# A stack of three dynamic depthwise filters: the identity-matmul sums of the second and third operator as 64x64 matmuls, more of them a tile, and the residual added by TensorE

## The chip, the cores and the metric

One Trainium2 chip, all eight of its cores. Each core computes two of the sixteen images with the same program and exchanges nothing with the others. The metric is the device time of the slowest core in microseconds (us), median of several runs; lower is better.

## The reference

Three "dynamic filter" operators (called ddf 0, 1 and 2 here) are applied to an image x of 64 channels and 192x192 pixels. Each one multiplies nine shifted copies of its input by a factor per channel (`cf`) and a factor per pixel (`sf`) and adds the nine products. Cut to what matters:

```
def ddf(x):                                # once with each operator's weights
    sf = normalise_over_taps(Ws @ x + bs)  # 9 spatial factors a pixel
    cf = normalise_over_taps(mlp(x.mean((2, 3))))   # 9 factors a channel
    return sum(shift(x, u, v) * cf[:, t] * sf[t] for t, (u, v) in taps)

y = x + conv3x3(leaky_relu(ddf_0(x))) + bc  # first layer, conv over 64 channels
out = y + ddf_2(relu(ddf_1(y)))             # second layer; y is the residual
```

The sums over channels (`Ws @ x`, the convolution) are in float32.

## The kernel before

The 128 partitions hold the 64 channels of the upper half of the image (96 rows) and of the lower half. A tile is 4 rows of both halves, 128x768 numbers; there are `TILES` = 24 tiles an operator, 72 an image, 144 a core. Positions (`pos`) 0 to 8 of a tile are its nine taps. The order of every engine's work is written out by hand as one loop over images, operators, tiles and positions, with semaphores between the engines.

- **TensorE (PE)**, function `step` of the block `nc.tensor`: at each position `spread_filter` (L1218) copies the tap's spatial factors to all partitions with a pair of bf16 matmuls into one of two PSUM buffers, `spread[0]` and `spread[1]`. The pair for position p waits for the product of position p-2, which frees the buffer. Behind that pair come, at set positions: `variance` (L1154), `take_high` (L1167), `take_middle` (L1174) and `filt` (L1146), which compute the filters of later tiles; in ddf 0 the convolution (`convolve`, L1261), among it `HALF_ROWS` pieces, pairs of which are four 64x64 matmuls; and in ddf 1 and 2 `accumulate`, which adds products of the tile before into the PSUM tensor `acc` with `add` (L1186): a matmul with the 128x128 identity over half a tile (384 columns, float32).
- **VectorE (DVE)**: at each position one product (L1054), image times `cf` times spread factor, 128x768. Behind position 2 it runs `normalise` (L854). In ddf 1 and 2 the product of tap 8 (`SEED`) goes straight into `acc`, onto which TensorE then adds; the other eight go to slots of `prod`. In ddf 2 the product of tap 2 (`JOINED`) goes back into the spread buffer, and a second instruction (L1081) adds the residual y to it, fetched from memory into `kept`. Hence the spread buffer of position 2 is freed by L1081.
- **GpSimd (POOL)**, L570: sums of products, 128x768, in the order of `ADDS_SHARED`. `TOTAL` is the slot `prod[par]`, where tap 0's product lies; a pair (into, tap) adds slot `tap` to slot `into`. An addition waits for the latest of the products that it touches for the first time.
- **ScalarE (ACT)**: `invert`, `round_high`, `round_middle`, `round_low` and `square` for the filters of later tiles, and `finish`, which takes the finished sum out of `acc` (L651 with Relu into `img_b` and a row sum in ddf 1, L655 into `result` in ddf 2) and signals `tile_done`.
- **SP** issues all DMAs, among them the stores of `result`.

In ddf 1 the first `EARLY` = 3 tiles are summed by GpSimd alone, while the convolution still uses `acc`; the other 21 tiles, and the 24 of ddf 2, are called shared. For a shared tile i TensorE adds at positions 1 to 4 of tile i+1 the two halves of tap 6's and of tap 7's product, and at positions 5 and 6 the two halves of GpSimd's total: six `add` matmuls. The last tile of ddf 1 has an order of its own: three additions by GpSimd (`ADDS_LAST`), two by VectorE (`last_adds`, L977), and the six `add` matmuls at once; ddf 2 can't start before its mean is known.

## Time and profile before

| | |
|---|---|
| median of 3 runs | 1629.51 us (1626.96 to 1633.19) |
| the profiled execution: its own time | 1629.89 us |
| its span, slowest core (first to last instruction) | 1628.0 us |
| spans of the eight cores | 1622.2 to 1628.0 us |
| mean granted TensorE clock of the cores | 0.970 to 0.975 of 2.4 GHz |

The shares below are of that span. "Busy" of TensorE counts a matmul from its start to its modelled end, so it says that something was in the array, not that the array was full. A group "x2" of `add` is one float32 matmul: the trace records two passes for each.

### The profile page before, as it was taken

What the parts mean: (1) busy time and instruction counts of PE and PEld (TensorE: products, weight loads), DVE (VectorE), ACT (ScalarE), POOL (GpSimd) and SP (SyncE); (2) the same over time, 40 slices, a digit from 0 to 9 for tenths busy, and PEclk for the clock granted to TensorE, in tenths of its full rate; (3) what the DMA queues carried; (4) which work ended last, traced back from release to release, by engine and by line L of the source; (5) the groups of instructions that cost most, each with busy time, mean ns of one, the idle gap of its engine ahead of it and who ended that gap; (6) DMA issues with size and microseconds to landing.
All of it is one profiled execution on the core that took longest, in us unless ns stands there. A gap on an engine that the chain in (4) does not pass through costs nothing.

```text
span 1628.0 us, 23888 instructions; the slowest of 8 cores (1622.2 to 1628.0 us)
## 1 busy us (share of the span) xinstructions
PE 1431.9 (88%) x8002; PEld 509.1 (31%) x8011; DVE 1494.3 (92%) x1834; ACT 599.5 (37%) x1664; POOL 1401.2 (86%) x790
## 2 busy tenths in 40 slices
PE   2689999988999989989888999998899998998997
PEld 1122222223333333333332222222333333333332
DVE  3599999998999988999999999999999998899996
ACT  3433333343443424444433333333333433333331
POOL 0299999979999967999889999997999996799997
PEclk9899999998999989999999999999899999899999
DMA  9522222221222234656422222222222212233332
GB/s 171 103 60 49 57 52 52 58 54 52 62 78 64 75 84 123 159 152 154 135 72 47 60 49 57 52 50 54 64 63 62 80 63 70 87 101 101 104 101 76
DMA packets 150043, 130.57 MB, mean 80 GB/s; under 512 B 44130, under 2 KB 137442, under 8 KB 149922
## 3 DMA queue, kind: packets, MB, share of 16 engines
q1 hardware_dynamic: 149922, 129.05, 30.7%
q8 instruction: 64, 1.05, 0.3%
q14 instruction: 57, 0.47, 0.1%
HBM read 50.75 MB, written 58.98 MB: 67 GB/s over the span
## 4 chain that ended last, share of the span: by engine, by line
PE 38%; DVE 28%; issue 14%; POOL 14%; DMA 2%; SPq 2%; ACT 1%; POOLq 0%; DVEq 0%; ACTq 0%
PE acc L1186 17%; POOL prod L570 14%; DVE prod L1054 13%; PE spread L1218 10%; PE acc L1261 7%; DVE spread L1054 4%; DVE acc L1054 4%; DVE prod L949 3%; DVE img_a L962 1%; DMA img_a<-in_x 1%; DVE prod L1081 1%; PE p_chain L1146 1%; SPq L384 1%; PE p_chain L1154 1%; PE p_norm L1167 1%
## 5 line engine op out<-in xcount | busy, mean ns | idle before, releaser
L570 POOL TENSOR_TENSOR prod<-prod 128x768 f32<-128x768 f32 x782 | 1400.4, 1818 | 220.1 <-DVE prod L1054 94.1
L1054 DVE SCALAR_TENSOR_TENSOR prod<-img_a,cf,spread 128x768 f32<-128x768 f32 x705 | 691.9, 1011 | 44.9 <-PE spread L1218 33.5
L1218 PE MATMUL spread<-filters,wcopy 54*128 54x384 bf16 x2592 | 444.1, 338 | 134.4 <-DVE prod L1054 53.8
L1186 PE MATMUL acc<-prod,ident 128*128 128x384 f32 x1080 | 505.9, 553 | 5.5 <-DVE acc L1054 4.1
L1261 PE MATMUL acc<-img_b,wconv 128*64 128x384 f32 (+3 forms) x2400 | 367.0, 496 | 2.7 <-DMA img_b<-result 2.5
L1054 DVE SCALAR_TENSOR_TENSOR prod<-img_b,cf,spread 128x768 f32<-128x768 f32 x336 | 327.9, 1011 | 17.0 <-PE spread L1218 10.2
L1218 PEld LDWEIGHTS spread<-filters,wcopy 54*128 54x128 bf16 x2592 | 130.7, 93 | 678.9 <-issue 371.9
L1186 PEld LDWEIGHTS acc<-prod,ident 128*128 128x128 f32 x1080 | 166.4, 193 | 104.3 <-issue 93.4
L617 ACT ACTIVATE parts<-p_norm 128x192 bf16<-128x192 f32 x144 | 47.7, 331 | 284.2 <-PE p_norm L1167 284.2
L597 ACT ACTIVATE rstd<-p_chain,masks 128x192 f32<-128x192 f32 x144 | 60.8, 422 | 244.5 <-PE p_chain L1154 244.5
L1261 PEld LDWEIGHTS acc<-img_b,wconv 128*64 128x64 f32 (+1 forms) x2400 | 98.8, 134 | 88.1 <-issue 85.2
L612 ACT ACTIVATE parts<-p_norm 128x192 bf16<-128x192 f32 x144 | 47.7, 331 | 208.2 <-DVE p_norm L854 202.9
L1054 DVE SCALAR_TENSOR_TENSOR spread<-img_a,cf,spread 128x768 f32<-128x768 f32 x96 | 97.8, 1019 | 2.8 <-PE spread L1218 2.7
L1154 PE MATMUL p_chain<-squares,wvar 128*128 128x192 f32 x288 | 89.0, 392 | 12.5 <-ACT squares L588 12.5
L622 ACT ACTIVATE parts<-p_norm 128x192 bf16<-128x192 f32 x144 | 47.0, 326 | 104.5 <-PE p_norm L1174 104.5
L949 DVE TENSOR_TENSOR prod<-prod,spread 128x768 f32<-128x768 f32 x90 | 85.2, 947 | 0.2
L602 ACT ACTIVATE rstd<-rstd,masks 128x192 f32<-128x192 f32 x144 | 65.7, 456 | 4.7
L1154 PEld LDWEIGHTS p_chain<-squares,wvar 128*128 128x128 f32 x288 | 45.3, 196 | 60.8 <-issue 44.2
L854 DVE SCALAR_TENSOR_TENSOR p_norm<-p_chain,bcol,rstd 128x192 f32<-128x192 f32 x144 | 60.7, 422 | 3.7 <-ACT rstd L604 3.7
L655 ACT ACTIVATE result<-acc 128x768 f32<-128x768 f32 x48 | 39.0, 812 | 66.7 <-PE acc L1186 66.7
L588 ACT ACTIVATE squares<-p_chain,bcol 128x192 f32<-128x192 f32 x144 | 60.6, 421 | 3.6 <-PE p_chain L1146 3.6
L962 DVE SCALAR_TENSOR_TENSOR img_a<-acc,bconv,img_a 128x384 f32<-128x384 f32 (+1 forms) x100 | 59.3, 597 | 0.0
(97 smaller groups left out, 816.7 us busy)
## 6 DMA issues: line engine op xcount, KB each, us to landing
parts_dram<-parts SPq DMA_DIRECT2D x144, 144.0 KB, 1.8
img_b<-result SPq DMA_DIRECT2D x192, 96.0 KB, 2.2
y_dram<-img_a SPq DMA_DIRECT2D x48, 384.0 KB, 2.7
kept<-y_dram SPq DMA_DIRECT2D x48, 384.0 KB, 3.6
result_dram<-result SPq DMA_DIRECT2D x96, 192.0 KB, 3.6
img_a<-in_x SPq DMA_DIRECT2D x44, 384.0 KB, 7.6
filters<-parts_dram SPq DMA_DIRECT2D x288, 40.5 KB
img_a<-in_x SPq DMA_DIRECT2D x4, 432.0 KB, 6.9
```

The costliest lines, as they stand in the source:

```text
L570: nc.gpsimd.tensor_tensor(out=dst, in0=dst, in1=prod[:, slots[tap], :], op=ALU.add).then_inc(sum_step, 1)
L588: nc.scalar.activation(squares[:], p_filt, ACT.Square, bias=bcol[:, ddf:ddf + 1]).then_inc(squares_ready, 1)
L597: nc.scalar.activation(rstd[:], p_var, ACT.Ln, bias=masks[:, 3:4]).then_inc(inv_step, 1)
L602: nc.scalar.activation(rstd[:], rstd[:], ACT.Ln, bias=masks[:, 2:3]).then_inc(inv_step, 1)
L854: nc.vector.scalar_tensor_tensor(out=normed, in0=p_filt, scalar=bcol[:, ddf:ddf + 1], in1=rstd[:], op0=ALU.add, op1=ALU.mult).then_inc(nor ...
L949: nc.vector.tensor_tensor(out=flat(dst), in0=flat(prod[:, slot, :]), in1=psum_rows(spread[buf]), op=ALU.add).then_inc(pair_ready, 1)
L962: op = nc.vector.scalar_tensor_tensor(out=y, in0=part, scalar=bconv[:, 0:1], in1=y, op0=ALU.add, op1=ALU.add)
L1054: nc.vector.scalar_tensor_tensor(out=dst, in0=patch, scalar=cf[:, min(ddf, 1), tap:tap + 1], in1=psum_rows(spread[buf]), op0=ALU.mult, op1 ...
L1154: nc.tensor.matmul(p_var, lhsT=wvar[:], rhs=squares[:], start=True, stop=True).then_inc(var_ready, 1)
L1186: return nc.tensor.matmul(psum_rows(acc, 2 * chunk, 2), lhsT=ident[:], rhs=flat(prod[:, slot, chunk * CHUNK:(chunk + 1) * CHUNK]), start=F ...
L1218: mm = nc.tensor.matmul(psum_rows(spread[(par + pos) % 2], 2 * chunk, 2), lhsT=wcopy[c, tap, :], rhs=flat(filters[c, par, :]), start=True, ...
L1261: mm = nc.tensor.matmul(psum_rows(acc[m], 2 * odd + j, count), lhsT=weights, rhs=rows(img_b[rows_in], at, count, v), start=piece in OPENS ...
```

## The change

- `add(tile)` adds a whole tile, 128x768, by four matmuls with 64x64 blocks of the identity: for each chunk of 384 columns and each half of the partitions. The chunk chooses the output partitions (0 to 63 or 64 to 127), the half chooses the PSUM bank, so the four use the four 64x64 quarters of the array. Before, a whole tile was two 128x128 matmuls. `acc` then holds the sum in another layout (chunk on partitions, half on banks).
- TensorE sums five items a tile in ddf 1 (taps 6, 5, 7, 8 and GpSimd's total) and six in ddf 2 (the residual `kept` as the first). `PE_SAME` puts tap 6 at position 8 of the same tile, `PE_SAME_KEPT` the residual at position 6 besides. `PE_NEXT` puts items 5, 7, 8 and the total at positions 0 to 3 of the next tile.
- VectorE no longer adds the residual (L1081 goes), and tap 8's product goes to a new slot of `prod` instead of `acc`; tap 2's goes to its slot.
- GpSimd does four additions a shared tile: (TOTAL, 1), (TOTAL, 2), (5, 4), (TOTAL, 3), instead of five. The last tile of ddf 1 has no order of its own, and `last_adds` goes.
- ScalarE's `finish` of a shared tile in ddf 1 is four instructions of 64x384 with a row sum each, instead of one of 128x768; in ddf 2 it is one copy as before, in the new layout. `finish` stands ahead of `round_middle` in ScalarE's order, where it stood behind it.
- `filt` of the third tile ahead goes from position 7 to 6 in ddf 1 and to 5 in ddf 2.
- The stores of ddf 2 are two DMAs a tile as before, by chunk instead of by half: runs of 384 numbers instead of 768.
- The waits: TensorE's first item of a tile waits for `tile_done` of the tile before (VectorE's `SEED` product waited for it); item 5 waits for GpSimd's third addition; the residual item waits for `kept_in` and signals `residual_joined`.

```
-ADDS_SHARED = ((TOTAL, 1), (5, 2), (TOTAL, 3), (5, 4), (TOTAL, 5))
+ADDS_SHARED = ((TOTAL, 1), (TOTAL, 2), (5, 4), (TOTAL, 3))
-ADDS_LAST = ((TOTAL, 1), (5, 2), (TOTAL, 3))
-ADDS_DVE = ((5, 4), (TOTAL, 5))
+PE_SAME = {8: 6}
+PE_SAME_KEPT = {6: KEPT, 8: 6}
+PE_NEXT = {0: 5, 1: 7, 2: 8, 3: TOTAL}
+FILT_SHARED = (7, 6, 5)
...
-                    for half in range(HALVES):
-                        dst = out[ds(im, 1), :, ds(i * ROWS + half * HROWS, ROWS), :]
...
+                    for chunk in range(2):
+                        at = (i * ROWS + chunk * 2) * W
+                        dst = out.rearrange("b c (h r) w -> b c h (r w)", h=HALVES)[im, :, :, at:at + CHUNK]
...
-                    nc.scalar.activation(rows(img_b, place(1, i) * ROWS + 1, ROWS, 1),
-                                         flat(prod[:, par, :]) if alone(ddf, i) else psum_rows(acc), ACT.Relu,
-                                         accum_out=sums[:, ds(i, 1)]).then_inc(tile_done, 1)
+                elif ddf == 1:
+                    for half in range(HALVES):
+                        for chunk in range(2):
+                            h = slice(half * C, (half + 1) * C)
+                            op = nc.scalar.activation(
+                                rows(img_b[h], place(1, i) * ROWS + 1 + 2 * chunk, 2, 1),
+                                flat(acc[chunk * C:(chunk + 1) * C, half * BANK:half * BANK + CHUNK]), ACT.Relu,
+                                accum_out=sums[h, 2 * i + chunk:2 * i + chunk + 1])
+                    op.then_inc(tile_done, 1)
...
-            def add(slot, chunk, stop=False):
-                return nc.tensor.matmul(psum_rows(acc, 2 * chunk, 2), lhsT=ident[:],
-                                        rhs=flat(prod[:, slot, chunk * CHUNK:(chunk + 1) * CHUNK]),
-                                        start=False, stop=stop, skip_group_check=True)
+            def add(tile, start=False, stop=False):
+                for chunk in range(2):
+                    for half in range(HALVES):
+                        h = slice(half * C, (half + 1) * C)
+                        mm = nc.tensor.matmul(acc[chunk * C:(chunk + 1) * C, half * BANK:half * BANK + CHUNK],
+                                              lhsT=ident[h, h], rhs=tile[h, chunk * CHUNK:(chunk + 1) * CHUNK],
+                                              start=start, stop=stop, skip_group_check=True)
+                return mm
...
+            def accumulate(im, ddf, i, par, item):
+                first = item == (KEPT if ddf == 2 else 6)
+                if first:
+                    pe.wait_ge(tile_done, finished(im, ddf) + i)
...
+                if item is TOTAL:
                     pe.wait_ge(sum_step, added(im, ddf, i + 1))
+                    add(prod[:, par, :], stop=True).then_inc(acc_ready, 1)
+                elif item == KEPT:
+                    pe.wait_ge(kept_in[par], (im * (TILES // 2) + i // 2 + 1) * 16)
+                    add(kept[:, par, :], start=True).then_inc(residual_joined, 1)
+                elif item == 5:
+                    pe.wait_ge(sum_step, added(im, ddf, i) + ADDS_SHARED.index((5, 4)) + 1)
+                    add(prod[:, SLOTS[item], :])
+                else:
+                    add(prod[:, SLOTS[item], :], start=first)
...
-                        if ddf and i > 0 and not alone(ddf, i - 1):
-                            accumulate(im, ddf, i - 1, 1 - par, pos)
+                        if ddf and i > 0 and not alone(ddf, i - 1) and pos in PE_NEXT:
+                            accumulate(im, ddf, i - 1, 1 - par, PE_NEXT[pos])
+                        if not alone(ddf, i) and pos in same_items(ddf):
+                            accumulate(im, ddf, i, par, same_items(ddf)[pos])
...
-                        if pos == (FILT_AT if convolving else 7) and third:
+                        if pos == (FILT_AT if convolving else FILT_SHARED[ddf]) and third:
```

## Rows read from the trace of the kernel before

**Rows 1.** The page: busy time of each engine, and the issues of the stores

```profile
PE 1431.9 (88%) x8002; PEld 509.1 (31%) x8011; DVE 1494.3 (92%) x1834; ACT 599.5 (37%) x1664; POOL 1401.2 (86%) x790
...
result_dram<-result SPq DMA_DIRECT2D x96, 192.0 KB, 3.6
```

**Rows 2.** Busy us (x instructions) of each engine in 20 us stretches, PEclk the granted clock

```profile
400.00:420.00 20.00, 19.39 (x82) 6.88 (x80) 17.23 (x20) 7.28 (x20) 16.87 (x11) 0.86 0.16 45
...
480.00:500.00 20.00, 19.34 (x93) 7.20 (x91) 19.56 (x22) 7.41 (x20) 19.51 (x11) 1.00 0.23 68
...
600.00:620.00 20.00, 18.90 (x65) 6.25 (x65) 14.92 (x17) 5.18 (x14) 14.29 (x9) 0.57 0.34 80
```

**Rows 3.** Timeline, a shared tile of ddf 1: start us, length us, engine, line, operation

```profile
481.89 9.04 POOL L570 TENSOR_TENSOR prod<-prod 128x768 f32<-128x768 f32 x5 [0.17 <-DVE prod L1054]
...
482.66 0.34 PE L1218 MATMUL spread<-filters,wcopy 54*128 54x384 bf16 x2
...
483.58 0.34 PE L1218 MATMUL spread<-filters,wcopy 54*128 54x384 bf16 x2
...
484.03 1.02 DVE L1054 SCALAR_TENSOR_TENSOR acc<-img_a,cf,spread 128x768 f32<-128x768 f32 x1
...
484.96 2.86 DVE L1054 SCALAR_TENSOR_TENSOR prod<-img_a,cf,spread 128x768 f32<-128x768 f32 x3
...
485.11 0.34 PE L1218 MATMUL spread<-filters,wcopy 54*128 54x384 bf16 x2
...
486.22 0.34 PE L1218 MATMUL spread<-filters,wcopy 54*128 54x384 bf16 x2
...
488.06 4.08 DVE L1054 SCALAR_TENSOR_TENSOR prod<-img_a,cf,spread 128x768 f32<-128x768 f32 x4
...
491.86 0.34 PE L1218 MATMUL spread<-filters,wcopy 54*128 54x384 bf16 x2
```

**Rows 4.** Timeline, ddf 2: the residual addition of two tiles in a row

```profile
701.73 0.95 DVE L1081 TENSOR_TENSOR prod<-kept,spread 128x768 f32<-128x768 f32 x1
...
711.65 0.94 DVE L1081 TENSOR_TENSOR prod<-kept,spread 128x768 f32<-128x768 f32 x1
```

**Rows 5.** Timeline, ddf 0: `variance`, and a pair of `HALF_ROWS` pieces behind a spread pair

```profile
205.76 0.59 PE L1154 MATMUL p_chain<-squares,wvar 128*128 128x192 f32 x2
...
206.29 0.34 PE L1218 MATMUL spread<-filters,wcopy 54*128 54x384 bf16 x2
...
207.38 0.34 PE L1218 MATMUL spread<-filters,wcopy 54*128 54x384 bf16 x2
...
207.65 0.88 PE L1261 MATMUL acc<-img_b,wconv 64*64 64x384 f32 x8
...
208.46 0.34 PE L1218 MATMUL spread<-filters,wcopy 54*128 54x384 bf16 x2
```

**Rows 6.** Groups by line and form: count, busy us, mean ns of one

```profile
L1261 PE MATMUL acc<-img_b,wconv 64*64 64x384 f32 x1104 | 120.4, 507 | 0.0
...
L622 ACT ACTIVATE parts<-p_norm 128x192 bf16<-128x192 f32 x144 | 47.0, 326 | 104.5 <-PE p_norm L1174 104.5
...
L651 ACT ACTIVATE img_b<-acc 128x768 f32<-128x768 f32 x42 | 34.1, 813 | 41.4 <-PE acc L1186 41.4
```

**Rows 7.** Timeline, ddf 2's second tile: two spread pairs with one `add` between

```profile
606.82 0.50 PE L1218 MATMUL spread<-filters,wcopy 54*128 54x384 bf16 x2
...
608.83 0.50 PE L1218 MATMUL spread<-filters,wcopy 54*128 54x384 bf16 x2
```

**Rows 8.** Timeline, end of ddf 1, first image: the last six `add`, then `finish`

```profile
586.30 4.14 PE L1186 MATMUL acc<-prod,ident 128*128 128x384 f32 x12 [1.19 <-DVE acc L1054]
...
590.48 0.81 ACT L651 ACTIVATE img_b<-acc 128x768 f32<-128x768 f32 x1 [5.08 <-PE acc L1186]
```

**Rows 9.** Timeline, end of the kernel: four `add` before the total, the last `finish`

```profile
1617.59 2.85 PE L1186 MATMUL acc<-prod,ident 128*128 128x384 f32 x8 [1.71 <-DVE acc L1054]
...
1623.51 0.81 ACT L655 ACTIVATE result<-acc 128x768 f32<-128x768 f32 x1 [7.32 <-PE acc L1186]
```

More of the change, by code:

```diff
@@ L558, in step @@
                         pool.wait_ge(product_ready, m * TAPS + max(positions.index(t) for t in fresh) + 1 + PRIMED)
-                    if ddf == 2 and JOINED in fresh:
-                        pool.wait_ge(residual_joined, im * TILES + i + 1 + PRIMED)
                     if unscaled(im, ddf, i) and (late := [t for t in fresh if t in SCALED]):
@@ L649, in finish @@
                     act.wait_ge(acc_ready, im * (2 * TILES - EARLY) + (ddf - 1) * TILES + i + 1 - EARLY)
-                if ddf == 1:
-                    nc.scalar.activation(rows(img_b, place(1, i) * ROWS + 1, ROWS, 1),
-                                         flat(prod[:, par, :]) if alone(ddf, i) else psum_rows(acc), ACT.Relu,
-                                         accum_out=sums[:, ds(i, 1)]).then_inc(tile_done, 1)
-                else:
-                    nc.scalar.activation(flat(result[:, par, :]), psum_rows(acc),
+                if ddf == 1 and alone(ddf, i):
+                    nc.scalar.activation(rows(img_b, place(1, i) * ROWS + 1, ROWS, 1), flat(prod[:, par, :]), ACT.Relu,
+                                         accum_out=sums[:, 2 * i:2 * i + 1]).then_inc(tile_done, 1)
+                elif ddf == 1:
[7 more added lines that the diff above has]
+                    op.then_inc(tile_done, 1)
+                else:
+                    nc.scalar.activation(result[:, par, :].rearrange("p (h x) -> p h x", h=HALVES),
+                                         acc[:].rearrange("p (h x) -> p h x", h=HALVES)[:, :, 0:CHUNK],
                                          ACT.Copy).then_inc(tile_done, 1)
@@ L709, in step @@
                     columns(im, TILES - 1, 1)
+                if ddf and i > 0:
+                    finish(im, ddf, i - 1, 1 - par)
                 if ahead(ddf, i, 2, more):
@@ L716, in step @@
                     columns(im, i - 1, 1 - par)
-                if ddf and i > 0:
-                    finish(im, ddf, i - 1, 1 - par)
                 if last_of is not None:
@@ L964, in conv_store @@
                     op.then_inc(conv_stored if odd else even_stored, 1)
-                def last_adds():
-                    dve.wait_ge(product_ready, (im * PER_IMAGE + 2 * TILES) * TAPS + PRIMED)
-                    for k, (into, tap) in enumerate(ADDS_DVE):
-                        dve.wait_ge(sum_step, added(im, 1, TILES - 1) + k + 2)
-                        if k:
-                            dve.wait_ge(dve_sum_step, im * len(ADDS_DVE) + k)
-                        dst = prod[:, 1 if into is TOTAL else SLOTS[into], :]
-                        nc.vector.tensor_tensor(out=dst, in0=dst, in1=prod[:, SLOTS[tap], :],
-                                                op=ALU.add).then_inc(dve_sum_step, 1)
                 for ddf in range(DDFS):
@@ L1006, in step @@
                             slot = slots_of(ddf, i).get(tap)
-                            if tap in gathered(ddf, i) or (ddf == 2 and tap == JOINED):
+                            if tap in gathered(ddf, i):
                                 dst = psum_rows(spread[buf])
@@ L1011, in step @@
                                 dst = flat(prod[:, par, :])
-                            elif not own and tap == SEED:
-                                dst = psum_rows(acc)
                             else:
@@ L1031, in step @@
                                 dve.wait_ge(tile_done, finished(im, 1) + i - 1)
-                            if not own and tap == SEED and i:
-                                dve.wait_ge(tile_done, finished(im, ddf) + i)
-                            if (ddf, i, tap) == (1, EARLY, SEED):
-                                dve.wait_ge(conv_stored, (im + 1) * GROUPS + PRIMED)
                             dve.wait_ge(spread_ready, n * TAPS + pos + 1)
@@ L1072, in step @@
                                 channel_weigh(im, ddf)
-                            if ddf == 2 and tap == JOINED:
-                                dve.wait_ge(product_ready, n * TAPS + pos + 1 + PRIMED)
-                                dve.wait_ge(kept_in[par], (im * (TILES // 2) + i // 2 + 1) * 16)
-                                if (count := freed(im, ddf, i, SLOTS[JOINED])) is not None:
-                                    dve.wait_ge(sum_step, count)
-                                nc.vector.tensor_tensor(out=flat(prod[:, SLOTS[JOINED], :]), in0=flat(kept[:, par, :]),
-                                                        in1=psum_rows(spread[buf]), op=ALU.add).then_inc(residual_joined, 1)
                             if ddf == 2 and more:
@@ L1207, in spread_filter @@
                     pe.wait_ge(pair_ready, pairs_summed(im, ddf, i - 1) + pos + 1)
-                if ddf == 2 and pos >= 2 and order(im, ddf, i)[pos - 2] == JOINED:
-                    pe.wait_ge(residual_joined, im * TILES + i + 1 + PRIMED)
                 if hidden_of is not None:
@@ L1348, in image_body @@
                         pe.wait_ge(product_ready, (base + TILES) * TAPS + PRIMED)
-                        for tap in range(TAPS):
-                            accumulate(im, ddf, TILES - 1, 1, tap)
+                        for item in PE_NEXT.values():
+                            accumulate(im, ddf, TILES - 1, 1, item)
                     elif ddf == 2:
```

42 lines of the change are left out of this document (13 added, 29 removed).

## The prediction, made before the changed kernel was run

> **What bounds the kernel now.** I read the page first. VectorE is busy for 92% of the span, TensorE for 88%, GpSimd for 86%, ScalarE for 37% [rows 1]; three engines so close together do not name a bound, so I went to stretches. In the middle of ddf 1 TensorE, VectorE and GpSimd are each busy for over 19.3 of 20 us [rows 2]. The timeline of one tile then shows what closes the cycle. I write pair p for the spread matmuls of position p and product p for VectorE's instruction on them.
>
> In ddf 1 the same pair (7) starts at 482.66 and at 491.86, so a tile takes 9.20 us [rows 3]. Pair 8 starts 0.92 after pair 7. Product 8 starts 0.45 after pair 8 (484.03). It ends at 485.05 and pair 1, which needs its buffer, starts at 485.11, so from the start of a product to the pair two positions later is 1.08. From pair 1 to the next pair 7, the six slots with an `add` (one with `take_high` besides), are 6.75. The sum 0.92 + 0.45 + 1.08 + 6.75 is 9.20, all of the tile: a loop that runs mostly through TensorE, whose slot with an `add` is 1.11 long (485.11 to 486.22). VectorE by itself would need less: products start 0.93 apart (484.03, 484.96), and `normalise` adds 0.33 (from 484.96 to 488.06 are three products and it, 3.10), so 9 x 0.93 + 0.33 = 8.70. GpSimd needs 9.04 for five additions and waits 0.17 before them: it is only that far from bounding too.
>
> In ddf 2 the residual addition stands in VectorE's order and holds back the pair behind it; from one to the next are 9.92 us [rows 4]. At the start of ddf 1's shared tiles and of ddf 2 TensorE's granted clock is at its lower level (1.2 GHz) for part of the stretch: 0.86 and 0.57 on average over 20 us mean 5.6 and 17.2 us at the lower level [rows 2]. A slot with an `add` is 2.01 there [rows 7].
>
> **The change, part by part.**
>
> *TensorE's item.* Four 64x64 matmuls of 384 float32 columns, in four quarters of the array, are what two `HALF_ROWS` pieces are today. In the timeline of ddf 0 the four start 0.27 behind the pair before them, and the next pair starts 0.81 later, a slot of 1.08 [rows 5]; over the kernel 1104 records, 138 such groups, cover 120.4 us, 0.87 from first start to modelled end [rows 6]. So a whole tile costs about what half a tile costs with 128x128 matmuls (1.11 a slot), and I take 0.81. Bounds: 0.70, as the new matmuls write one run of 384 columns where the convolution's write two of 192; 0.88, the length of the row of the group itself, if none of its end overlaps what follows.
>
> *Where the items stand.* Five items instead of six half ones make less work for TensorE, but four stand in a row behind one at position 8. Position 8: 1.08. Position 0: pair 0.27, `variance` 0.53 (205.76 to 206.29 [rows 5]), item 0.81, together 1.61. Positions 1 to 3: 3 x 1.08 = 3.24. From pair 8 to pair 4 that is 5.93, while VectorE would take 5 x 0.93 + 0.33 = 4.98. So VectorE still waits for TensorE, at product 4. Then the loop closes through VectorE: product 4 starts 0.45 behind pair 4, product 6 another 1.86 later, pair 8 another 1.08. A tile is 5.93 + 0.45 + 1.86 + 1.08 = 9.32. Ddf 2's residual item at position 6 lies in the light part: pair 6 (1.08 behind product 4) plus its slot of 1.08 and one of about 0.5 end at 3.11 behind pair 4, pair 8 cannot start before 3.39. It is hidden with 0.28 to spare. The loop being the same, ddf 2 takes 9.32 as well.
>
> *Ddf 1*: 9.32 instead of 9.20, over 19 periods in each of two images: +4.6. *Ddf 2*: 9.32 instead of 9.92, over 21 periods in each image: -25.2.
>
> *The stretches at the lower clock.* A slot with an item there is taken at the same 2.01 as one with an `add`. In ddf 1 the first shared tile gets an item at position 8 and the next one at position 0, where the pair now runs alone; the lighter positions 4 to 6 give part of this back. I take +1.75 an image, +3.5. In ddf 2 VectorE's first two tiles lose the residual addition but meet three items more at the lower clock; I take -1.3 an image, -2.6. Bounds for the four places together: -6 to +15, the latter if each stays at the lower clock for most of one tile more.
>
> *ScalarE's finish in ddf 1.* A copy of 192 columns is 326 ns and of 768 813 ns [rows 6], so 384 columns are about 0.49 and four 1.96 instead of 0.81. The total's item is done about 1.3 behind pair 3, which is 0.15 behind pair 4, so `finish` ends at 2.1 and `round_middle`, now behind it, at 2.45 (all from pair 4). `take_middle` stands behind pair 7, at 0.45 + 0.93 + 1.08 + 0.27 = 2.73. Hidden by 0.28; and as pair 8 has to wait until 3.39 anyway, only a `finish` of more than about 2.7 would lengthen the tile. `tile_done`, for which item 6 at position 8 now waits, is there at 2.1 too.
>
> *GpSimd.* Four additions, 7.2 us of 9.3. The third waits for product 5 (slot 5 is its target), which ends 2.4 behind pair 4; two additions later, at 6.0, the total stands, and its item is issued at 8.5. Item 5 needs 4.2 and is issued at 5.3. GpSimd drops out of the loop: nothing.
>
> *VectorE.* Tap 8 into SBUF instead of PSUM: nothing (1.02 against the mean 1.01). No other instruction is added.
>
> *Ends.* End of ddf 1: now 4.18 from the first of the last `add` to `finish`, and 0.81 for it [rows 8]. Afterwards four items, for which I take the 2.85 of four `add` [rows 9], and 1.96 + 0.04: -0.15 an image, -0.3. End of the kernel: now 5.92 from the last product to `finish` [rows 9], as the total waits for GpSimd; afterwards GpSimd is done 0.8 behind the last product and the four items set the time, 2.95: -3.0. The stores' runs are half as long; a store takes 3.6 us [rows 1] with two tiles' time to land, and only the last one is bare: nothing, at most +0.5. The residual's fetch gets more time, as it is needed at position 6 instead of 2.
>
> Sum: +4.6 - 25.2 + 3.5 - 2.6 - 0.3 - 3.0 = -23.0. The profiled execution's own time is 1629.89 (span 1628.0), 0.4 above the median of 1629.51. So 1607.
>
> *A rule against this order.* The convolution's four matmuls go through the quarters by columns first (two with the same rows of the array, then the other two); the new ones alternate between the halves of the rows, so the third has the rows of the first. Today's group shows no serial part: eight records in 0.88 us. The Trainium skill, "TensorE: Matmul & The Clock Gate", section "Part 3: Packing small matmuls — row/col tiling", says that a weight load overlaps a running matmul only where its row group is another one. Taken at its word, the third load would wait in the new order, and in the convolution's the second; the 0.88 of the trace speaks against it.
>
> **The rivals.**
>
> *The four waits in the new order* (serial): the third and fourth matmul of an item run behind the first two, an item is 2 x 0.81 = 1.62 and the tile 9.32 + 5 x 0.81 = 13.4. Over 80 tiles +324: about 1930. Chance 0.04. That is what the rule just named would give.
>
> *VectorE alone bounds*: the burst is absorbed, because the pairs run ahead of the products or an item follows a pair or an item more cheaply (0.68 and less). Then 8.70 in both: 38 x 0.50 + 42 x 1.22 = 70 less, and 3.3 at the ends: 1556. Against it: in today's ddf 1 a slot of 1.11 with products 0.93 apart is passed on in full, and the loop of 9.20 has no slack. Chance 0.10.
>
> *The burst costs more*: an item of 0.87 to 0.89 (the modelled end counts, or switching between the forms of pair, `variance` and item). Each 0.01 is 5 x 80 x 0.01 = 4 us; the gain is gone at 0.81 + 0.06 = 0.87. At 0.88: 1635. Chance 0.15.
>
> *The clock* (ends slower): ddf 1 now keeps TensorE busy for 19.3 of 20 us; afterwards, from pair 4 to 8, 3.4 us hold some 2 us of work. The clock fell where TensorE had little to do, at the start of both operators. If it fell inside them too, a tile at 1.2 GHz would be 4 x 2.01 + 3.0 + 0.45 + 1.86 + 1.08 = 14.4, 5.1 more. From five more such tiles in the whole kernel on (23 / 5.1) the change is no gain, and with every fourth tile of 90 it gives 1607 + 115 = 1722. For it: every boundary now costs clock. Against it: TensorE never stands empty for a whole position. Chance 0.12.
>
> **How the numbers follow.** Forecast 0.59, serial 0.04, VectorE alone 0.10, burst dearer 0.15, clock 0.12. The forecast's own range, from an item of 0.78 to 0.84 (12 either way) and the clock at the starts, is 1590 to 1624. The range reaches into dearer bursts and the mild clock cases up, and to items of 0.72 down: 1570 to 1650. What is left out is the pure VectorE case (0.10), serial (0.04) and half of the clock case (0.06). A measurement here can tell about 0.5%, 8 us, from no change. Faster by more: 0.56 of the forecast, 0.10, and 0.02 of the dearer burst, 0.68. Within: 0.03, 0.08 of the dearer burst, 0.02 of the clock, 0.13. Slower: 0.19.
>
> **What would show it.** In the changed profile: the group of `add` with 64x64 forms, its sixteen LDWEIGHTS and matmul records a slot, and pairs 1.08 apart at positions 1 to 3; pair 8 to pair 4 at 5.9; a tile of 9.3 in both operators, VectorE with one idle stretch of some 0.6 a tile, before product 4, put down to the pair; L1081 gone; GpSimd idle for 2 us a tile; ScalarE's four pieces within 2.1 us. Pairs further apart than 1.15 at positions 1 to 3 mean the dearer burst or serial; PEclk below 1.0 in the middle of ddf 1 or 2 means the clock; tiles of 8.7 mean VectorE. I would also be wrong if `finish` in four pieces took over 2.7 us.

## The result, and the profile after

| | before | after |
|---|---|---|
| median of 18 runs | 1629.96 us | 1635.59 us |
| ratio after / before (95% interval) | | 1.0033 (1.0017 to 1.0050) |
| span read below | 1628.0 us (core 2) | 1628.2 us (core 5) |
| mean granted clock of that core | 0.972 | 0.957 |

The change gave nothing: slower by 0.3%, within the 0.5% that I set as the limit of what can be told. In some executions, of before and of after alike, half of the cores run part of the time at a lower clock; the ratios leave out those that this clearly lengthened, and as cores 0 to 3 did it in part of ddf 0 (which the change does not touch) in the profiled execution of after, every row of after here is of core 5, whose span stands beside the 1628.0 of before.

**The items**, the group of the new `add` (busy us, mean ns of one), and ScalarE's pieces:

```profile
L1161 PE MATMUL acc<-prod,ident 64*64 64x384 f32 x3600 | 419.5, 540 | 2.1 <-DVE prod L1038 2.1
...
L654 ACT ACTIVATE img_b<-acc 64x384 f32<-64x384 f32 x168 | 81.6, 486 | 14.1 <-PE acc L1161 8.1
```

**A tile of ddf 1 with the clock up** (timeline; L1191 is the spread pair, L1161 the item, L1126 `variance`, L1139 `take_high`, L1118 `filt`, L1146 `take_middle`):

```profile
530.79 0.34 PE L1191 MATMUL spread<-filters,wcopy 54*128 54x384 bf16 x2
...
530.92 0.48 ACT L654 ACTIVATE img_b<-acc 64x384 f32<-64x384 f32 x1
...
531.41 0.34 PE L1191 MATMUL spread<-filters,wcopy 54*128 54x384 bf16 x2 [0.28 <-DVE prod L1038]
...
532.34 0.34 PE L1191 MATMUL spread<-filters,wcopy 54*128 54x384 bf16 x2 [0.40 <-DVE prod L1038]
...
533.20 0.19 ACT L654 ACTIVATION_READ_ACCUMULATOR img_b<-acc 64x1 f32 x1
...
533.80 0.26 PE L1146 MATMUL p_norm<-parts,minus 128*128 128x192 bf16 x1 [0.20 <-ACT parts L614]
...
534.18 0.34 PE L1191 MATMUL spread<-filters,wcopy 54*128 54x384 bf16 x2
...
534.45 0.88 PE L1161 MATMUL acc<-prod,ident 64*64 64x384 f32 x8
...
535.26 0.34 PE L1191 MATMUL spread<-filters,wcopy 54*128 54x384 bf16 x2
...
536.86 0.34 PE L1191 MATMUL spread<-filters,wcopy 54*128 54x384 bf16 x2
...
537.93 0.34 PE L1191 MATMUL spread<-filters,wcopy 54*128 54x384 bf16 x2
...
540.08 0.34 PE L1191 MATMUL spread<-filters,wcopy 54*128 54x384 bf16 x2
```

Pair 4 starts at 530.79 and again at 540.08: a tile of 9.29. An item is the 0.88 of [rows 5] and its slot 1.08 (534.18 to 535.26), position 0 is 1.60, positions 1 to 3 are 1.07 each, pair 8 to pair 4 is 5.90, pair 4 to pair 8 is 3.39. That is the loop that I had worked out, to 0.03.

**But the tile before it was not like that.** The timeline from pair 8 of tile 15 on (tiles are counted from 0; the tile above is 16):

```profile
521.93 0.50 PE L1191 MATMUL spread<-filters,wcopy 54*128 54x384 bf16 x2
...
522.36 1.56 PE L1161 MATMUL acc<-prod,ident 64*64 64x384 f32 x8
...
523.85 0.50 PE L1191 MATMUL spread<-filters,wcopy 54*128 54x384 bf16 x2
...
526.71 0.50 PE L1191 MATMUL spread<-filters,wcopy 54*128 54x384 bf16 x2
...
528.63 0.35 PE L1191 MATMUL spread<-filters,wcopy 54*128 54x384 bf16 x2
```

The pair takes 0.50 instead of 0.34 and the item 1.56 instead of 0.88, as in the stretches at 1.2 GHz at the start of ddf 2 [rows 7]. The windows (PEclk is the number behind the five engines; ddf 1 is 347 to 616 and 1130 to 1396, ddf 2 616 to 846 and 1396 to the end):

```profile
400.00:420.00 20.00, 18.18 (x123) 5.25 (x125) 14.54 (x17) 9.10 (x27) 12.97 (x8) 0.77 0.20 57
...
480.00:500.00 20.00, 17.03 (x147) 5.33 (x145) 19.07 (x23) 12.26 (x37) 15.29 (x9) 1.00 0.23 68
520.00:540.00 20.00, 18.32 (x135) 5.33 (x135) 16.20 (x20) 9.46 (x28) 13.03 (x8) 0.83 0.20 63
...
680.00:700.00 20.00, 18.40 (x165) 5.91 (x167) 18.82 (x22) 9.65 (x23) 15.55 (x9) 1.00 0.67 179
...
1320.00:1340.00 20.00, 17.71 (x130) 5.17 (x128) 16.27 (x20) 10.79 (x32) 13.52 (x8) 0.83 0.19 61
```

0.83 over 20 us means 6.8 us at half clock, and VectorE's work drops from 19.1 to 16.2 with it. Where before had 1.00 in the middle of ddf 1 [rows 2], the clock now falls there again and again: tile after tile takes 9.29, 10.14, 11.40, and in most places then the same again. In the window of ddf 2 shown it stays at 1.00 and nearly all tiles of that operator take 9.29. Behind its first two tiles ddf 2 has a single fall, 3.4 us long from 791.5 on, in a tile in which TensorE had stood waiting for ScalarE:

```profile
791.59 0.34 PE L1139 MATMUL p_norm<-parts,minus 128*128 128x192 bf16 x1 [1.31 <-ACT parts L609]
```


Pair 4 to pair 8 is the light part of a tile. Cut exactly to it, in ddf 1 and then in ddf 2:

```profile
530.79:534.18 3.39, 2.25 (x22) 0.73 (x18) 3.39 (x5) 2.85 (x11) 2.30 (x2) 1.00 0.00 0
705.36:708.76 3.40, 2.87 (x31) 0.94 (x28) 3.40 (x5) 1.47 (x4) 2.87 (x3) 1.00 0.60 146
```

TensorE is busy for 2.25 of 3.39 us in ddf 1, and for 2.87 in ddf 2, where the residual item stands at position 6. That one item is the difference between the operators in this part, and what the experiments take up.

The trace also shows where in a tile the clock falls. The light part of tile 15 (pair 4 at 518.54, pair 8 at 521.93), and what follows it:

```profile
518.45:521.87 3.42, 2.34 (x22) 0.73 (x18) 3.42 (x5) 2.88 (x11) 2.87 (x3) 1.00 0.00 0
521.87:528.69 6.82, 6.76 (x34) 1.78 (x34) 3.88 (x5) 2.32 (x6) 3.01 (x3) 0.50 0.31 94
```

The clock goes down at the very end of the light part and stays down through the items. Cores 4 to 7 show 55 falls in ddf 1 behind the first five tiles, and each begins between 0.7 us ahead of a pair 8 and 0.6 behind it, though a tile is 9.3 us long. A shortage of work spread over the whole tile would give no such place.

### The profile page after: what moved, and what is told of

Same layout as the page of the kernel before. It is cut to its first block, busy times and chain, and to the rows that moved or that the text cites. A ratio compares the mean times of both kernels' runs of the same rounds, so it can differ in the third digit from the quotient of the medians.

```text
span 1651.0 us, 29686 instructions; the slowest of 8 cores (1626.7 to 1651.0 us)
## 1 busy us (share of the span) xinstructions
PE 1458.0 (88%) x10915; PEld 455.0 (28%) x10915; DVE 1443.7 (87%) x1782; ACT 676.5 (41%) x1916; POOL 1252.6 (76%) x704
## 4 chain that ended last, share of the span: by engine, by line
PE 38%; DVE 38%; issue 14%; POOL 4%; DMA 3%; SPq 2%; ACT 1%; DVEq 0%; POOLq 0%; ACTq 0%
DVE prod L1038 28%; PE acc L1161 11%; PE acc L1242 10%; PE spread L1191 10%; POOL prod L567 4%; DVE spread L1038 4%; PE p_chain L1126 4%; DVE prod L955 3%; PE p_chain L1118 2%; DMA img_a<-in_x 1%; DVE img_a L968 1%; DMA parts_dram<-parts 1%; SPq L383 1%; DVE p_norm L860 1%; PE acc L1131 1%
## 5 line engine op out<-in xcount | busy, mean ns | idle before, releaser
L567 POOL TENSOR_TENSOR prod<-prod 128x768 f32<-128x768 f32 x696 | 1251.8, 1817 | 391.2 <-DVE prod L1038 235.9
L1038 DVE SCALAR_TENSOR_TENSOR prod<-img_a,cf,spread 128x768 f32<-128x768 f32 x747 | 727.6, 1010 | 105.2 <-PE spread L1191 94.9
L1191 PE MATMUL spread<-filters,wcopy 54*128 54x384 bf16 x2592 | 452.4, 347 | 123.6 <-DVE prod L1038 80.7
L1038 DVE SCALAR_TENSOR_TENSOR prod<-img_b,cf,spread 128x768 f32<-128x768 f32 x432 | 413.2, 1010 | 30.5 <-PE spread L1191 27.4
L1161 PE MATMUL acc<-prod,ident 64*64 64x384 f32 x3600 | 421.2, 542 | 2.1 <-DVE prod L1038 2.1
L1242 PE MATMUL acc<-img_b,wconv 128*64 128x384 f32 (+3 forms) x2400 | 395.6, 530 | 1.3 <-DMA img_b<-result 1.3
L1191 PEld LDWEIGHTS spread<-filters,wcopy 54*128 54x128 bf16 x2592 | 126.6, 93 | 711.7 <-issue 404.4
L1161 PEld LDWEIGHTS acc<-prod,ident 64*64 64x64 f32 x3600 | 98.6, 138 | 95.2 <-issue 89.8
L1126 PE MATMUL p_chain<-squares,wvar 128*128 128x192 f32 x288 | 96.1, 420 | 13.6 <-ACT squares L585 13.6
L654 ACT ACTIVATE img_b<-acc 64x384 f32<-64x384 f32 x168 | 81.7, 486 | 14.0 <-PE acc L1161 8.1
L1126 PEld LDWEIGHTS p_chain<-squares,wvar 128*128 128x128 f32 x288 | 48.8, 211 | 66.3 <-issue 50.4
```

The source lines that it names most:

```text
L567: nc.gpsimd.tensor_tensor(out=dst, in0=dst, in1=prod[:, slots[tap], :], op=ALU.add).then_inc(sum_step, 1)
L654: op = nc.scalar.activation(rows(img_b[h], place(1, i) * ROWS + 1 + 2 * chunk, 2, 1), flat(acc[chunk * C:(chunk + 1) * C, half * BANK:half ...
L1038: nc.vector.scalar_tensor_tensor(out=dst, in0=patch, scalar=cf[:, min(ddf, 1), tap:tap + 1], in1=psum_rows(spread[buf]), op0=ALU.mult, op1 ...
L1126: nc.tensor.matmul(p_var, lhsT=wvar[:], rhs=squares[:], start=True, stop=True).then_inc(var_ready, 1)
L1161: mm = nc.tensor.matmul(acc[chunk * C:(chunk + 1) * C, half * BANK:half * BANK + CHUNK], lhsT=ident[h, h], rhs=tile[h, chunk * CHUNK:(chun ...
L1191: mm = nc.tensor.matmul(psum_rows(spread[(par + pos) % 2], 2 * chunk, 2), lhsT=wcopy[c, tap, :], rhs=flat(filters[c, par, :]), start=True, ...
```

## The experiments

Theory A: the clock falls in ddf 1 because of the light part without an item. The rival in each case is in the expectation. `warm(n)` (L1131) is in the kernel already: n bf16 matmuls of 512 columns whose result nobody reads. Medians stand beside the kernel before on the same chip (1629.9 to 1630.6).

**1. Filler in the light part of ddf 1.**

```
+                        if ddf == 1 and i > EARLY and pos == 6:
+                            pe.wait_ge(tile_done, finished(im, 1) + i)
+                            warm(3)
```

> The changed kernel with three bf16 filler matmuls (512 columns, about 0.21 us each at the full clock) at position 6 of ddf 1's shared tiles, into acc once the tile before has been taken out; the first item of the tile overwrites them. Theory A (the clock: in ddf 1 TensorE has too little to do from pair 4 to pair 8 and its clock falls in two tiles of three; in ddf 2 the residual item at position 6 fills that stretch): PEclk 1.0 in the middle of ddf 1, tiles of 9.3 to 9.4 instead of the mix of 9.3, 10.1 and 11.4, time about 1602 (the tiles over 9.29 add up to 42 us, of which some 8 belong to the start of the operator and stay). Theory B (ScalarE's finish in four pieces, 2.4 us instead of 1.0, and round_middle behind it make the filters late, and the tile long): no gain, or a loss of up to 0.6 a tile, since TensorE gets more work and the filters come no earlier, 1636 to 1660.

Measured: 1615.79, ratio 0.9919 (0.9903 to 0.9936), 14 us above what I expected. Pure extra work made the kernel 1.2% faster than the changed one (1635.59). Windows of core 5:

```profile
480.00:500.00 20.00, 18.02 (x156) 5.66 (x152) 18.30 (x21) 10.95 (x33) 14.44 (x8) 1.00 0.25 69
520.00:540.00 20.00, 18.02 (x156) 5.63 (x148) 18.30 (x21) 10.85 (x32) 14.92 (x9) 1.00 0.20 64
```

The clock holds at 1.00 (no core has a fall in ddf 1 behind the first five tiles) and the tiles are uniform, but at 9.77 and not 9.29. The filler row says why:

```profile
524.03 0.82 PE L1131 MATMUL acc<-wcopy,minus 128*128 128x512 bf16 x3 [0.30 <-ACT img_b L654]
```

It writes into `acc` and so waits for `finish`, which ends late. Experiment 9 takes that up.

**2. The same light part made in ddf 2**: the residual item is dropped (the residual is left out of the output), so TensorE has less to do.

```
-PE_SAME_KEPT = {6: KEPT, 8: 6}
+PE_SAME_KEPT = {8: 6}
```

> The changed kernel without the residual item at position 6 of ddf 2; the residual is left out of the output, everything else stays (kept is still fetched). Theory A: with LESS work TensorE's clock falls in ddf 2 as it does in ddf 1, PEclk about 0.85 to 0.9 there, tiles of 10 to 11.4 among those of 9.3, and the kernel gets some 40 us slower, about 1670. Theory B (ddf 1 suffers from its finish; ddf 2 has a finish of one piece): ddf 2 stays at 9.29 a tile and PEclk 1.0, about 1630 to 1636.

Measured: 1666.42, one run. 48 items fewer, and about 31 us more. Core 5, with ddf 2 now in windows at 0.83, and its light part with 2.12 of 3.39 us busy:

```profile
680.00:700.00 20.00, 17.46 (x130) 5.06 (x122) 16.27 (x19) 8.90 (x20) 13.33 (x8) 0.83 0.53 141
...
711.72:715.11 3.39, 2.12 (x22) 0.72 (x19) 3.39 (x5) 1.51 (x5) 2.84 (x3) 1.00 0.55 200
```

Ddf 2 shows the same sequence as ddf 1 now, 9.29, 10.14, 11.40. Nothing else of ddf 1's (its four-piece `finish`, its store) was brought along, so taking work out of the light part is enough. Here too the falls begin at its end, in ddf 2 within 1.3 us of a pair 8 on all cores.

**3. An item moved into the light part**: item 5 at position 7 of its own tile, GpSimd adds all its four products into the total, the residual at position 5 (and `filt` of ddf 2 at 6).

```
-ADDS_SHARED = ((TOTAL, 1), (TOTAL, 2), (5, 4), (TOTAL, 3))
+ADDS_SHARED = ((TOTAL, 1), (TOTAL, 2), (TOTAL, 3), (TOTAL, 4))
-PE_SAME = {8: 6}
-PE_SAME_KEPT = {6: KEPT, 8: 6}
-PE_NEXT = {0: 5, 1: 7, 2: 8, 3: TOTAL}
+PE_SAME = {7: 5, 8: 6}
+PE_SAME_KEPT = {5: KEPT, 7: 5, 8: 6}
+PE_NEXT = {1: 7, 2: 8, 3: TOTAL}
```

> The changed kernel with item 5 (tap 5 alone) at position 7 of its own tile instead of the pair sum at position 0 of the next, GpSimd's four additions all into the total, and in ddf 2 the residual item at position 5 with filt at 6. The light stretch of ddf 1 is then from pair 4 to pair 7, 2.5 us instead of 3.4, and position 0 has only variance. The loop by the slots that the traces show: pair 7 to pair 4 is 1.28 + 1.08 + 0.80 + 3.24 = 6.40, and 0.45 + 0.93 + 1.08 close it at 8.86 a tile in both operators. Theory A: the clock stays up if the shorter light stretch is enough, about 1566 to 1580; if it is not, tiles of 8.9 mixed with longer ones, 1600 to 1615. Theory B: ddf 1 gains at most what the burst gives (0.4 a tile, 17 us), as finish is as long as before: about 1600 with PEclk as low as in the changed kernel.

Measured: ratio 0.9667 (0.9648 to 0.9686), about 1576. Tiles of 8.82 in ddf 1 without a break, and of 9.14 in ddf 2, some of image 0 up to 13.6 (core 0, and the rows below): there the residual item waits for `finish`, which stands on ScalarE behind a rounding that waits for a DMA.

```profile
707.29 0.33 ACT L609 ACTIVATE parts<-p_norm 128x192 bf16<-128x192 f32 x1 [2.38 <-DMA parts_dram<-parts]
...
708.37 1.18 PE L1161 MATMUL acc<-kept,ident 64*64 64x384 f32 x8 [1.23 <-ACT result L660]
```

**4. Finish in two pieces** of 128x384 (two rows of each half land in the other half's place: the layout of the output is changed, the work is not). It asks whether ScalarE's 2.5 us of pieces, and not the light part, bring the clock down.

```
                     for half in range(HALVES):
-                        for chunk in range(2):
-                            h = slice(half * C, (half + 1) * C)
-                            op = nc.scalar.activation(
+                        op = nc.scalar.activation(
...
+                            flat(acc[:, half * BANK:half * BANK + CHUNK]), ACT.Relu,
```

> The changed kernel with ddf 1's finish in two instructions of 128x384 instead of four of 64x384; they put the rows of the two halves in each other's place, so the numbers of the output are others. ScalarE's finish is 1.2 us instead of 2.4. Theory B: filters in time, ddf 1 at 9.29 a tile with PEclk 1.0, about 1602. Theory A: TensorE has the same work in the same positions, the clock falls as before (PEclk 0.83 to 0.91 in 20 us stretches of ddf 1), 1630 to 1638.

Measured: 1624.5, one run. The falls are still there, in the same windows:

```profile
520.00:540.00 20.00, 17.98 (x133) 5.19 (x129) 16.19 (x20) 7.04 (x22) 12.97 (x8) 0.83 0.21 64
```

Behind the first five tiles the loss to falls in ddf 1 is 28 us in both images together, where it was 35 (core 5); over all cores it is 25 to 32, where cores 4 to 7 of after had 34.9 to 35.3. The two ends of ddf 1 are shorter too, together by 3.6. So `finish` has a small share in the falls that I can't explain further, and it isn't the cause.

**5. As 3, with the residual back at position 6.**

```
-PE_SAME_KEPT = {5: KEPT, 7: 5, 8: 6}
+PE_SAME_KEPT = {6: KEPT, 7: 5, 8: 6}
-FILT_SHARED = (7, 6, 6)
+FILT_SHARED = (7, 6, 5)
```

> The order with item 5 at position 7 (labelled e3_five_at_7), but with the residual item of ddf 2 back at position 6 and filt at 5. By the slots: pair 6 is 1.53 behind pair 4, then 1.08, 1.28, 1.08, 0.80 and 3.24: 9.01 a tile in ddf 2 instead of the 9.14 seen with it at position 5, where it waits for ScalarE's finish. Over 44 tiles that is 6 us less, and in the first image the residual item no longer stands still when finish is late behind a late round_high (tiles of 9.8 to 13.6 there): 1560 to 1570 against 1575. If the wait for finish is not what makes ddf 2 9.14, it stays at 9.1 to 9.3 and the time at 1575 or above.

Measured: 1568.51, ratio 0.9617 (0.9600 to 0.9634). Ddf 2's tile is 8.97. The light part of a tile of ddf 1 now, and the 20 us around it:

```profile
515.16 0.34 PE L1191 MATMUL spread<-filters,wcopy 54*128 54x384 bf16 x2
515.42 0.88 PE L1161 MATMUL acc<-prod,ident 64*64 64x384 f32 x8
516.23 0.26 PE L1146 MATMUL p_norm<-parts,minus 128*128 128x192 bf16 x1
516.42 0.34 PE L1191 MATMUL spread<-filters,wcopy 54*128 54x384 bf16 x2
```

```profile
480.00:500.00 20.00, 18.39 (x163) 5.79 (x161) 19.86 (x23) 11.95 (x35) 16.76 (x10) 1.00 0.25 69
```

One move does two things. The 0.81 leaves position 0, where it lay in the row of slots that VectorE waited for (1.60 becomes 0.79), and costs only 0.34 at position 7 (3.73 instead of 3.39): 9.29 - 0.81 + 0.34 = 8.82. And the light part holds 2.92 us of work (in 3.73), and the clock holds: no core has a fall in ddf 1 behind the first five tiles. VectorE is now busy for 19.86 of 20 us: 8.82 is next to its own 8.70.

**6. The same order with 128x128 items** (two matmuls a tile, with the layout, stores and `finish` of before): what the 64x64 form is worth.

```
                for chunk in range(2):
+                    mm = nc.tensor.matmul(psum_rows(acc, 2 * chunk, 2), lhsT=ident[:],
+                                          rhs=flat(tile[:, chunk * CHUNK:(chunk + 1) * CHUNK]),
```

> The changed kernel with the same items in the same positions, but each by two matmuls of 128x128 instead of four of 64x64 (with acc, finish and the stores in the layout of the kernel before). An item is 0.64 + 0.85 = 1.49 instead of 0.81: pair 8 to pair 4 is 9.33, a tile 12.7 in ddf 1 and about 13.1 in ddf 2, with the clock at 1.0 throughout. Time 1636 - 34 + 38 x 3.4 + 44 x 3.8, about 1900. If the forms cost alike (the four 64x64 do not overlap), it is near 1636; if finish in four pieces was a cost of its own, ddf 1 is better than that sum by up to 1 a tile.

Measured: 1930.13, one run. Ddf 2's tile is 12.84; pair to pair with an item between is 1.76, so an item is 1.49 instead of 0.81:

```profile
703.73 0.34 PE L1181 MATMUL spread<-filters,wcopy 54*128 54x384 bf16 x2
704.00 1.56 PE L1151 MATMUL acc<-prod,ident 128*128 128x384 f32 x4
705.49 0.34 PE L1181 MATMUL spread<-filters,wcopy 54*128 54x384 bf16 x2
```

I had expected about 1900 with the clock at 1.0 throughout. But in ddf 1 the clock falls in this form too (tiles of 12.48, 13.4, 14.4), on all cores within 0.9 us of a pair 8, although the items between keep TensorE busy for nearly twice as long: the form of the items is not what brings it down, and neither is a `finish` in four pieces, as it is in one here.

**7. One filler instead of three**, `warm(1)` behind `take_middle` at position 7.

```
+                        if ddf == 1 and i > EARLY and pos == 7:
+                            pe.wait_ge(tile_done, finished(im, 1) + i)
+                            warm(1)
```

> The changed kernel with one bf16 filler matmul (about 0.21 us) at position 7 of ddf 1's shared tiles, behind take_middle, into acc; by then finish is over, so it waits for nothing, and pair 8 has to wait longer than it takes. Theory A (the clock is all that separates the change from its forecast): the clock stays at 1.0, ddf 1's tiles are 9.3 to 9.4 and the time is 1604 to 1610, where the three fillers at position 6 (tiles of 9.77) gave 1616. If one filler is too little, a mix of 9.3 and longer tiles as in the changed kernel, 1615 to 1636. The rival, that ddf 1's tiles stay long for another reason once the clock is up: tiles of 9.7 with PEclk 1.0, about 1615.

Measured: 1629.49, ratio 1.0004 (0.9992 to 1.0017). Some windows at 1.00, others not:

```profile
480.00:500.00 20.00, 17.98 (x136) 5.44 (x132) 16.20 (x20) 10.14 (x31) 12.80 (x8) 0.86 0.21 61
```

The loss behind the first five tiles is 27 us instead of 35 (22 to 30 over all cores): a little work helps a little, three fillers or one item end the falls.

**8. Fillers at the starts**, on top of 5: `warm(2)` at positions 3 to 6 of ddf 1's first shared tile and 0 to 5 of ddf 2's first.

```
+                        if (ddf, i) == (1, EARLY) and 3 <= pos < 7:
...
+                            warm(2)
+                        if (ddf, i) == (2, 0) and pos < 6:
...
+                            warm(2)
```

> As e5_kept_at_6, with two fillers a position in ddf 1's first shared tile (positions 3 to 6) and in ddf 2's first tile (positions 0 to 5), where the clock falls at present. If the clock stays up there: the first shared tiles of ddf 1 at 9 to 10 instead of 12.1 and 10.5, ddf 2's first at 10 instead of 12.3, some 5 and 3 us an image, together 16 us less than e5_kept_at_6, about 1550. If fillers of 0.43 in a slot of 0.93 do not hold the clock, or cost what they save: within 3 us of e5_kept_at_6.

Measured: 1562.32, ratio 0.9577 (0.9554 to 0.9600). 6 us where I expected 16: the first shared tiles of ddf 1 in image 0 go from 12.1 and 10.7 to 10.4 and 8.8, but in image 1 the first goes from 11.4 to 12.2, and ddf 2's first two only from 20.0 and 20.6 together to 19.7 and 18.7 (core 5). I had overrated what these fillers would save.

**9. The filler without its wait**: 1 and 4 together (layout changed as in 4).

> The changed kernel with the three fillers of the filler run at position 6 of ddf 1 and with ScalarE's finish there in two pieces of 128x384 (each over all partitions, in which two rows of each half of a tile lie in the other half's place: the layout of the output is changed, the work is not). With the fillers alone a tile of ddf 1 was 9.77 us at full clock instead of the loop's 9.29. Theory A: those 0.48 us are the fillers' own wait for the finish in four pieces, as they stand in TensorE's order behind the wait for tile_done. A finish 0.9 to 1.4 us shorter takes that wait away: tiles of 9.29 to 9.4 at clock 1.00, 38 x 0.4 to 0.48 = 15 to 18 us less than the 1616 of the filler run, so 1598 to 1601. This would be the kernel that my forecast described, clock held: its 1607 would be right within its terms. Rival B: the 0.48 us are the fillers' own work, which displaces pair 7; then the tile stays at 9.7 to 9.8 and the time at about 1615.

Measured: 1597.00, ratio 0.9795 (0.9776 to 0.9815). Tiles of 9.39 at clock 1.00, and the filler no longer waits for ScalarE:

```profile
520.00:540.00 20.00, 18.48 (x156) 5.76 (x156) 19.05 (x24) 8.57 (x26) 15.51 (x10) 1.00 0.20 64
...
523.01 0.82 PE L1129 MATMUL acc<-wcopy,minus 128*128 128x512 bf16 x3
```

Of the 0.48 a tile, 0.38 was the wait and 0.10 is the filler's own. This is the changed kernel with its clock held, but for the filler and a `finish` of two pieces.

**10. The write of the filters ahead of the load**, on top of 8.

```
+                    if ahead(2, i, 2, more):
+                        write_parts(im, 2 * TILES + i + 2)
                     if more and i % 3 and piece < PIECES:
                         turn(piece)
                         piece += 1
-                    if ahead(2, i, 2, more):
-                        write_parts(im, 2 * TILES + i + 2)
```

> The fastest version so far (item 5 alone at position 7, warm starts: 1562.3) with one change in SP's order in ddf 2 of the first image: the write of parts to memory ahead of the load of the next image's rows, where it stood behind it. In that operator nine tiles are 0.4 to 2.8 us longer than the 8.97 of the second image, 10 us in all, and SP's queue shows the filters' placing waiting up to 5.5 us for the write that was issued behind the load. Theory A: the write then lands ahead of the load and the tiles of the first image are 8.97 as well: 5 to 10 us less, 1552 to 1557. Rival B: the load then collides with the placing or the store instead, since the bytes are the same and only their order changes: within 3 us of 1562, or slower, as the write's wait for ScalarE now delays the load, with long tiles in other places.

Measured: 1554.87, ratio 0.9541 (0.9527 to 0.9556), the fastest version of all, 4.6% under the kernel before. What SP's queue waited for from 610 to 780 us, in ddf 2 of image 0 (us in total, times, longest), first in 8 and then here:

```profile
SPq L410 <- DMA parts_dram<-parts: 59.4, 18, 5.7
SPq L395 <- ACT parts L619: 32.8, 17, 4.7
```

```profile
SPq L395 <- ACT parts L619: 76.0, 19, 5.3
SPq L410 <- DMA parts_dram<-parts: 16.0, 10, 3.7
```

SP waits as long as before in sum, but now for ScalarE ahead of the write instead of for the write itself. All tiles of that operator but the first and the last four are 8.97, where five more were longer in 8, by 4.9 us together (core 5). Most of the rest of that core's gain lies in single falls of the clock in ddf 1 of image 1 that 8 had and this run has not, which the order of the DMAs does not explain.

**What the experiments do not vary alone.** The filler and the moved item also raise the share of a whole tile in which TensorE is busy: 8.15 of 9.29 us in the changed kernel, 8.78 of 9.77 in 1, 8.01 of 8.82 in 5. In ddf 1 of experiment 6, where the clock falls, it is 11.12 of 12.47, which does not tell the two apart. What speaks for the light part, and against that share, is where every fall begins.

## Why the prediction was wrong

I predicted 1607 and faster; it was 1635.59 and no gain. The spans of single executions, cut by operator (core 2 of before, core 5 of after), set the terms beside what they measured:

| term | predicted | measured |
|---|---|---|
| ddf 1, the loop itself | +4.6 | +3.2 (9.29 instead of 9.20, 36 periods) |
| ddf 2, the loop itself | -25.2 | -26.0 (9.29 instead of 9.91, 42 periods) |
| start of ddf 1 (first five tiles) | +3.5 | -0.2 |
| start of ddf 2 (first two tiles) | -2.6 | -9.9 |
| end of ddf 1 | -0.3 | +1.3, partly clock |
| end of ddf 2 in both images | -3.0 | -4.4 |
| single longer tiles in ddf 2 | 0 | +0.7 |
| **clock inside ddf 1** | 0 | **+35.0** |
| sum | -23.0 | -0.3 |

The time is set by the slowest core, and core 5 is not it: in the execution of 1635.61 us the spans of the cores lie between 1625.9 and 1633.8, the longer ones at the lower mean clock. So the table explains why nothing was gained, and not the last 5 us between the medians.

**The step that failed** is the one by which the clock stood at 0 in the sum and at 0.12 among the rivals: "Against it: TensorE never stands empty for a whole position." The sentence is true (the longest gap of the light part is 0.40, ahead of 532.34) and it protects from nothing. In the kernel before, the same operator had TensorE busy for 19.34 of 20 us [rows 2], so no row of it could show what a light part of 3.4 us in each tile does. I had worked out that this part "holds some 2 us of work" (2.25 measured) and gave the idea too little for what it could cost. What the runs showed in its place: in ddf 1 the clock falls at the end of that part, 35.0 us in both images (34.9 to 35.3 on cores 4 to 7), more than the 23.0 that I had forecast as the gain.

The rival itself had the place right and the price too high. I costed a whole tile at 1.2 GHz, 5.1 more, and put it in both operators. A fall begins about where the items do, lasts some 7 us and costs 0.85 and 2.11 on two neighbouring tiles, 3.0 in three; and it stays out of ddf 2 but for the one at 791.5, as the residual item fills its light part. Experiment 2 takes that item out and gets the falls.

**The bound and the loop** were right: 5.90, 3.39 and 9.29 against 5.93, 3.39 and 9.32, the same in ddf 2. With the clock held the kernel takes 1597 (experiment 9), 10 under my 1607 although it carries 3.8 us of filler (38 x 0.10); the starts are most of that difference, and its `finish` of two pieces is some of it.

**The starts** were mis-sized: -10.1 together instead of +0.9. The first two tiles of ddf 2 gained 9.9 and not 2.6. In both images of before and then of after:

```profile
593.98:618.59 24.61, 20.03 (x75) 6.51 (x74) 19.42 (x25) 6.63 (x17) 14.77 (x9) 0.65 0.26 60
1372.24:1396.85 24.61, 20.06 (x74) 6.51 (x73) 19.42 (x25) 6.63 (x17) 14.77 (x9) 0.65 0.09 26
```

```profile
615.68:635.16 19.48, 16.46 (x126) 5.07 (x126) 17.12 (x20) 6.63 (x17) 12.83 (x8) 0.87 0.35 77
1395.69:1415.55 19.86, 16.83 (x126) 4.97 (x126) 17.63 (x23) 6.63 (x17) 12.81 (x8) 0.83 0.11 34
```

0.65 over 24.61 us is 17.2 us at 1.2 GHz; 0.87 and 0.83 are 5.1 and 6.8. I had kept the low stretch as long as it was, and no run shows why it got shorter. It is luck for the total: without it the changed kernel would have been slower by another 11 us.

**The item** was right at 0.81. The serial rival (13.4 a tile) did not come: in an order that alternates between the row halves the third and fourth matmul do not wait, and the slot is 1.08 as in the convolution's order. The Trainium skill, "TensorE: Matmul & The Clock Gate", section "Part 3: Packing small matmuls — row/col tiling", says that a weight load overlaps a running matmul only where the row group is another one. This trace does not agree: the third load of the item at 534.45 starts within 0.02 us of its first matmul, which has the same rows. The dearer burst did not come either. In a series, at the ends of ddf 1 and of the kernel, four items take 2.81 (row below), about 0.65 each, less than I had.

**ScalarE's pieces** were mis-sized: not 1.96 but 2.47 (530.92 to 533.39), as each piece carries a read of its accumulator and they follow 0.6 apart. `take_middle` then waits 0.20 and starts 3.01 behind pair 4, not 2.73. Pair 8 is still at 3.39, so it cost nothing in the tile, as I said it would below 2.7. It cost the 0.38 a tile in experiment 1, once something else waited for it, and the 0.5 at each end of ddf 1.

**The end of the kernel**: the last product ends at 1620.63, four items follow, `finish` starts at 1623.63. That is 3.0, as worked out (2.95), against 5.92 [rows 9].

```profile
1620.69 2.81 PE L1161 MATMUL acc<-prod,ident 64*64 64x384 f32 x32 [0.71 <-DVE prod L1038]
...
1623.63 0.81 ACT L660 ACTIVATE result<-acc 128x768 f32<-128x768 f32 x1 [7.15 <-PE acc L1161]
```

**VectorE alone** (8.70) did not bound after the change, but nearly does in experiments 5, 8 and 10, which is where the gain lay: not in fewer items, but in where they stand.

What stays open: why the falls come in some tiles only (where they follow one another they begin 30.7 us apart, as at 439.9 and 470.7), why the low stretch at the start of ddf 2 got shorter, and why `finish` in two pieces makes the falls a little cheaper.

## What to carry to other kernels

Work that a change takes off the busiest engine, or bunches up, leaves a light stretch somewhere else in the period; on TensorE such a stretch can cost the clock, and here that cost more than the work saved. So after costing a loop, write down for each stretch of it how long TensorE is busy, and where the trace of before has no stretch as light, carry a term for the clock and not just a rival. Look where in the period a fall begins: it points at the stretch. Spreading the same items more evenly was the cure that also shortened the loop; a filler cured only the clock.

## What the runs showed of the hardware that I had not expected

- With TensorE busy for 2.25 of 3.39 us once in each tile of 9.29, and no gap longer than 0.40, the granted clock went to 1.2 GHz for some 7 us in every 31. With one item more in that part (ddf 2, and ddf 1 in experiment 5) it stayed at 2.4 GHz in the regular tiles.
- Where in a tile the clock fell was no accident: in ddf 1 of the changed kernel (cores 4 to 7) and of experiments 2, 4, 6 and 7 (all cores) every fall behind the first five tiles begins within 0.9 us of a pair 8, the end of the light part.
- Less work made a kernel slower by 31 us (experiment 2, one run) and more work made it faster by 20 (experiment 1).
- A 64x64 item costs 0.81 between two bf16 pairs and about 0.65 in a series: (2.81 - 0.88) / 3.
- A piece of 64x384 with a row sum takes ScalarE 0.60 from start to start, though the ACTIVATE of it is 0.48; the rest is the read of the accumulator, 0.19.
